# Four of the first loads moved from SyncE's DMA queue to ScalarE's in an eight-core macaron block

### Which function is being tuned?

```python
x = x + 0.5 * ffn(layernorm(x))
x = x + mixer(layernorm(x))
x = x + 0.5 * ffn(layernorm(x))

def ffn(x):                       # 256 -> 512 -> 256, expert by argmax of a two-way gate
    h0 = gelu(x @ W0a.T + b0a);  out0 = h0 @ W0b.T + b0b
    h1 = relu(x @ W1a.T + b1a);  out1 = h1 @ W1b.T + b1b
    return where(argmax(x @ Wg.T) == 0, out0, out1)
```

### What was edited?

ScalarE issues, ahead of its own first instruction, the loads of the identity, of weight pair 0, of the parameters and of weight pair 2. SyncE issues what is left, in the order that it had. No computation, tile, semaphore or wait is changed.

```diff
+        def act_loads(a):
+            load_identity(a)
+            load_wa(a, 0)
+            load_params(a)
+            load_wa(a, 2)
...
-        def sp_identity(sp):
-            sp.dma_start(cst[:, 0:P], ident_in).then_inc(s_id, 16)
...
+        def load_identity(q):
+            q.dma_start(cst[:, 0:P], ident_in).then_inc(s_id, 16)
+
+        def load_params(q):
+            q.dma_start(prm[:, :], params).then_inc(s_prm, 16)
+
+        def load_wa(q, p):
             cols = slice(p * n_wa // NPAIR, (p + 1) * n_wa // NPAIR)
-            sp.dma_start(st_wa[:, cols], wa[p]).then_inc(s_wa[p], 16)
+            q.dma_start(st_wa[:, cols], wa[p]).then_inc(s_wa[p], 16)
...
         @block.sync
             sp_x(sp, 0)
             sp_x(sp, 1)
-            sp_identity(sp)
-            sp_wa(sp, 0)
-            sp_params(sp)
-            sp_wa(sp, 1)
+            load_wa(sp, 1)
             sp_x(sp, 2)
             sp_x(sp, 3)
-            sp_wa(sp, 2)
-            sp_wa(sp, 3)
+            load_wa(sp, 3)
             sp_gate(sp)
...
         @block.scalar
+            act_loads(a)
             act_warm(a)
             act_wa_hi(a, 0)
```

More of the change, by code:

```diff
@@ L969, in macaron @@
         ov = out.rearrange("(n p) d -> n p d", p=P)
+        def act_loads(a):
[3 more added lines that the diff above has]
+            load_wa(a, 2)
         def sp_x(sp, n):
             sp.dma_start(X[:, n, :], xv[n]).then_inc(s_x[n], 16)
-        def sp_identity(sp):
-            sp.dma_start(cst[:, 0:P], ident_in).then_inc(s_id, 16)
-        def sp_params(sp):
-            sp.dma_start(prm[:, :], params).then_inc(s_prm, 16)
-        def sp_wa(sp, p):
+        def load_identity(q):
[3 more added lines that the diff above has]
+        def load_wa(q, p):
             cols = slice(p * n_wa // NPAIR, (p + 1) * n_wa // NPAIR)
-            sp.dma_start(st_wa[:, cols], wa[p]).then_inc(s_wa[p], 16)
+            q.dma_start(st_wa[:, cols], wa[p]).then_inc(s_wa[p], 16)
         def sp_gate(sp):
```

### What did one profiled run look like?

One profiled execution on the slowest core, in us unless ns is written; L12 is line 12 of the kernel. 1 busy time (PEld: TensorE's weight loads), 2 busy tenths in 40 slices (PEclk: granted clock), 3 DMA queues, 4 the chain that ended last, 5 costly groups with the idle time before them and its releaser, 6 DMA issues.

```text
span 101.7 us, 2201 instructions; the slowest of 8 cores (101.5 to 101.7 us)
## 1 busy us (share of the span) xinstructions
PE 97.2 (96%) x772; PEld 87.5 (86%) x772; DVE 76.7 (75%) x204; ACT 65.0 (64%) x127; POOL 38.8 (38%) x52
## 2 busy tenths in 40 slices
PE   5999999999999999999999999999999999999990
PEld 4769989999999999799886977899868999999980
DVE  0359699919945999999978899999987386922661
ACT  5024999998994516999389569899675502176500
POOL 6020300099549304977564062496232622000000
PEclk9999999999999999999999999999999999999999
DMA  3799999500000000000000000000000000010012
GB/s 74 122 244 291 283 322 258 231 0 0 6 0 6 0 0 0 0 0 6 0 0 0 6 3 0 0 0 0 3 6 0 0 0 0 6 52 0 0 52 103
DMA packets 3040, 5.28 MB, mean 52 GB/s; under 512 B 467, under 2 KB 1747, under 8 KB 3030
## 3 DMA queue, kind: packets, MB, share of 16 engines
q1 hardware_dynamic: 3030, 5.15, 17.9%
HBM read 4.62 MB, written 0.52 MB: 51 GB/s over the span
## 4 chain that ended last, share of the span: by engine, by line
PE 74%; DVE 13%; ACT 5%; issue 5%; POOL 0%; DVEq 0%; POOLq 0%
PE bank L266 47%; PE bank L284 7%; DVE acc L616 6%; PE bank L893 4%; PE bank L943 4%; PE bank L437 4%; PE bank L531 2%; PE bank L889 2%; DVE X L560 1%; ACT L758 1%; ACT stage_ab L634 1%; ACT stage_ab L629 1%; PE bank L820 1%; DVE st L378 1%; PE bank L854 1%
## 5 line engine op out<-in xcount | busy, mean ns | idle before, releaser
L266 PE MATMUL bank<-wb_hi,hid_hi 128*128 128x256 f32 x64 | 18.2, 284 | 0.0
L266 PE MATMUL bank<-wb_lo,hid_hi 128*128 128x256 f32 x64 | 17.9, 279 | 0.0
L266 PE MATMUL bank<-wb_hi,hid_lo 128*128 128x256 f32 x64 | 17.9, 279 | 0.0
L266 PE MATMUL bank<-xt_hi,wa_hi 128*128 128x256 f32 x64 | 16.9, 286 | 0.0
L266 PE MATMUL bank<-xt_hi,wa_lo 128*128 128x256 f32 x64 | 16.5, 280 | 0.0
L499 ACT ACTIVATE hidf<-bank,prm 128x256 f32<-128x256 f32 x32 | 13.2, 470 | 4.0 <-PE bank L266 3.7
L512 DVE TENSOR_TENSOR hid_lo<-hidf,hid_hi 128x512 fp32r<-128x512 f32 x14 | 10.3, 759 | 5.3 <-ACT hid_hi L506 5.3
L616 DVE SCALAR_TENSOR_TENSOR acc<-bank,prm,acc 128x255 f32<-128x255 f32 (+5 forms) x30 | 13.5, 472 | 1.0 <-ACT acc L600 0.8
L266 PE MATMUL bank<-xt_lo,wa_hi 128*128 128x256 f32 x64 | 12.8, 281 | 0.0
L266 PEld LDWEIGHTS bank<-xt_hi,wa_hi 128*128 128x128 f32 x64 | 12.1, 189 | 0.1
L266 PEld LDWEIGHTS bank<-wb_hi,hid_hi 128*128 128x128 f32 x64 | 12.0, 188 | 0.1
(11 more groups left out here) (129 smaller groups left out, 222.8 us busy)
## 6 DMA issues: line engine op xcount, KB each, us to landing
stage_ab<-in_wa SPq DMA_DIRECT2D x4, 256.0 KB, 5.3
stage_ab<-in_wb SPq DMA_DIRECT2D x2, 512.0 KB, 6.7
stage_io<-in_win SPq DMA_DIRECT2D x1, 640.0 KB, 9.4
X<-in_x SPq DMA_DIRECT2D x4, 128.0 KB, 4.1
stage_io<-in_win SPq DMA_DIRECT2D x2, 256.0 KB, 9.8
stage_io<-in_wout SPq DMA_DIRECT2D x1, 512.0 KB, 10.6
out<-X SPq DMA_DIRECT2D x4, 128.0 KB, 1.7
cst<-in_cst SPq DMA_DIRECT2D x1, 192.5 KB, 9.4
```

Source lines behind the costliest of these rows:

```text
L266: ins = pe.matmul(dst, lhs(a, k), rhs(b, k), start=begin and n == 0, stop=end and n == len(passes) - 1)
```

### How long did it take before?

| | before |
|---|---|
| time, median of 2 runs | 104.4 us (104.02 to 104.77) |
| the profiled execution's own time | 103.53 us |
| its span, slowest of 8 cores | 101.7 us (the others 101.5 to 101.7) |
| PE busy | 97.2 us, 96% |
| DVE, ACT, POOL busy | 76.7, 65.0, 38.8 us |
| granted TensorE clock | 1.00 (0.997 on one core) |
| DMA | 5.28 MB, of which 5.15 MB on the queues that the program issues to |

### What was predicted before the run?

The prediction took token tile 1's landing to bound the kernel's start: 0 us taken off the path plus a likeliest 0.1 us of loss, from 104.4 us, gave 104.5 us, with a range of 103.4 to 105.7 us.

### Did it help?

New time over old: 1.0079, so slower.

The changed kernel took 105.96 us, the median of 15 runs (104.44 to 107.97), against 104.12 us, the median of 14 runs of before (103.69 to 104.77). The ratio is 1.0079 with a 95% interval of 1.0047 to 1.0112. Those seven make the difference between this ratio and the 1.8% between the two medians, and the experiments show that their low clocks come with this change. An eighth execution with such a core, of 105.96 us, stays in the ratio.

A forecast was written before the change was run, and what follows sets the result against it.

The forecast's parts named there:

- What starts the kernel is token tile 1, not a weight: At the kernel's start: the waits begin with token tile 1's 3.58 us load, landing at 4.75 us; earlier weights win nothing.
- Nothing is taken off the path, and the end moves by what the landing moves: Whole kernel: the sum taken off the path is 0; the end shifts only as token tile 1's landing does, either way.
- The competition costs at most 0.9 us, by 320 KB at 362 GB/s, and most of it fits into a hole in the DMA traffic: Ahead of token tile 1's landing: identity and weight pair 0 compete with it, costing at most 0.9 us, mostly absorbed.
- The hole at 3.5 to 4.0 us: Early load traffic before the change: engines moved only 2 GB/s there, so most of the competing 320 KB was to fit.
- A loss of 0.1 us as the likeliest: Token tile 1's landing: likeliest net effect 0.1 us of loss, between a 0.9 us loss and a 1.30 us gain.
- The strongest way to the other side: Start of kernel: token tile 1 held back 0.9 us, ScalarE's weights late too; 106.5 us; over 2% slower given 0.07.
- The 1.2 us taken there for the late weights: In the 106.5 us case: the first weights of ScalarE's queue start late, adding another 1.2 us.

### Why was the prediction right, and which terms were mis-sized?

The main cause: the loads on ScalarE's queue, weight pair 0 above all, run beside token tiles 0 and 1, which stood ahead of them in SyncE's single queue before. Token tile 1 landed at 6.14 us instead of 4.75 us on the slowest core, and everything up to the end of the kernel moved with it: the first layer from 8.87 to 10.26 us, the end of the span from 101.7 to 103.0 us. Over the runs the ratio is 1.0079 (1.0047 to 1.0112), so 0.8 us; the pair of traces, in which that of before took 103.53 us, below all 14 of its measured times, shows more. It doesn't come from the second queue as such: with only the identity and the parameters on it the kernel took 0.9975 (0.9929 to 1.002) of before, with only weight pairs 0 and 2 on it 1.0168 (1.0029 to 1.0306, a low clock in each execution included), token tile 1's statistics starting at 4.5 and 6.3 us at the latest.

The plain median of the change, 105.96 us, lies above the upper end of the predicted range, 105.7 us; the ratio on the 104.4 us that the prediction started from gives 105.2 us, inside it. Half of the executions had a cost, that of TensorE's clock, that the prediction didn't have at all.

- **What starts the kernel is token tile 1, not a weight: right.** The chain after runs through the same pieces with the same lengths, with 4.97 for 3.58 us of load at its head. There weight pair 0, issued 0.94 us earlier (1.16 for 2.10 us), was used only 0.13 us earlier. It holds only while the tile is late: with the identity and the parameters alone on the second queue the tile was earlier than before, and weight pair 0 held TensorE for up to 0.70 us.
- **Nothing is taken off the path, and the end moves by what the landing moves: right on the slowest core.** 1.39 us of landing gave 1.3 us of span. On a core where the tile landed early it isn't the whole truth: there DVE waited up to 1.30 us for the parameters (1.05 us before), ahead of the first weight's low part, and TensorE up to 0.69 us for that. The prediction had not looked at that wait. With the first use of the parameters moved out of the way the time didn't fall (1.0102, 1.0023 to 1.018), so it isn't what sets the time while token tile 1 is late.
- **The competition costs at most 0.9 us, by 320 KB at 362 GB/s, and most of it fits into a hole in the DMA traffic: mis-sized.** The delay was 1.39 us on the slowest core; by core the tile's statistics started from 0.6 us earlier to 2.1 us later, 1.2 us later on average. The rate was taken from a full stretch at 10 us; in the first 4.75 us the changed kernel moved 103 GB/s. Up to the tile's landing it had moved 0.79 MB instead of 0.37 MB. The hole at 3.5 to 4.0 us was read wrongly. It was no free room but a pause in which seven packets of 1 KB hung for 1.3 to 1.5 us, and after the change the DMA engines were 0.96 busy there at 80 GB/s. Besides, the tile's landing is that of the last of 16 parts, and one of them came 0.8 us behind the other fifteen.
- **A loss of 0.1 us as the likeliest: too small.** By the ratio the loss was 0.8 us. That this lies near the 0.9 us named as the bound is luck: the landing that it was to bound moved by up to 2.1 us.
- **What the prediction left out: TensorE's clock.** Idle for 2.05 to 2.41 us ahead of the turn, TensorE fell on four cores of two traces to a granted clock of 0.50 and ran the warming behind the turn, on some also the turn itself, at half speed. With the weight pairs alone on the second queue the four transposes of the slowest core took 1.08 for 0.67 us and its 12 warming matmuls 2.48 for 1.31 us, 1.6 us more. With the change that befell at least one core in 8 of 16 executions, before in none of 28; with 16 more warming matmuls in none of 6, at 1.0074 (1.0047 to 1.0101). This is what brings the plain medians 1.8% apart and not 0.8%. The page "TensorE: Matmul & The Clock Gate" of the Trainium skill tells of the same in its Part 1, on the clock gate: an idle TensorE goes back to 1.2 GHz. The windows agree, with 0.50 from 9 to 11 us on that core, which had idled 2.32 us. In the changed kernel's own trace the slowest core idled 2.63 us and kept 1.00, and with the parameters used later a core kept it after 2.91 us, so the length of the idle time alone doesn't decide it.

The strongest way to the other side, token tile 1 late and the weights of ScalarE's queue late as well, at 106.5 us, didn't come with the change: its first weight was used 0.02 to 2.0 us earlier than before, by core. The 1.2 us taken there for the late weights had no row behind it. Late weights came in two of the experiments, with an early tile. With ScalarE's loads held until token tile 0 was in, weight pair 0 was used at 9.2 to 10.5 us and the kernel took 1.0362 of before. With token tile 1 at the head of ScalarE's queue, the tile was early (statistics at 3.8 to 4.7 us), the weight was used at 8.2 to 9.2 us, the parameters at 9.3 to 10.3 us, and it took 1.0262. The opening is one budget of bytes: token tiles 0 and 1, identity, weight pair 0 and parameters are about 0.6 MB that all have to be there, and a second queue puts pair 1 and token tiles 2 and 3 among them.

Three points stay open. Before the change too there was a pause, from 3.8 to 4.4 us on core 4, in which no part of a load landed; why its packets hung isn't known, and a part of the later landing is that more parts of the tile fall behind it. It wasn't measured which part of the 0.8 us is due to the identity and which to weight pair 0; the run with the weights alone says that the pair is enough. And no run gave the tile its early landing back with everything else left as the change has it: where the tile was early again, the first weight was late.

### What carries over to other kernels?

A single load queue is a list of priorities; splitting it over two issuers gives up the order between the halves, and a load that opens the critical chain then shares the DMA engines with loads that are needed later. Before a load is moved to another queue, ask what will be in flight beside the first thing waited for, and size it by the rate of that stretch, not of a full one. A window with few GB/s isn't free room by itself: look whether packets that started earlier are still under way. A wait that grows ahead of TensorE can cost twice, once as idle time and once in its clock, and the second part shows only in some executions.

### What was not expected of the hardware?

- A load's place in its queue says little of when it is there once two queues are in flight. The parameters (28.5 KB), issued at 1.65 instead of 2.58 us, reached DVE at 7.6 to 8.5 us on the cores that waited for them, and at 6.6 to 7.5 us before.
- One of the 16 parts of a 128 KB load can land 0.8 us after the other 15, at 6.14 for 5.34 us, and the load counts as landed only then. The section "Queues, rings and completion order" of "DMA: Bandwidth & Descriptors" of the Trainium skill says that a part's semaphore increment lands only after every earlier write of its DMA engine, across queues. Here that is at most a small part of the delay. SyncE moves the two token tiles in 256 packets of 1 KB, and the 256th packet of this size didn't start before 5.70 us (4.39 us before), so the data itself was late. The trace doesn't tell which DMA engine carried it.
- A short delay of issue became a long delay of landing: with ScalarE's loads held until about 3 us, the 64 KB of identity let TensorE start its turn only at 8.40 us on the slowest core, behind what SyncE had in flight.
